# Group-norm statistics from every second stored row, token loads in seven parts, and new positions in the engines' orders

## The edit

The statistics are taken from the odd rows of `xpad` alone, on all 128 partitions: there the lower half holds the even rows of the image and the upper half the odd ones, so that the two halves together see every row once. Four instructions per image over seven rows each replace seven over eight rows. Four sign matrices (`part_sums`) join the four parts of a group (two row sets, two channels): the first gives the mean of means and of variances, the other three give signed sums of the means, whose squares add up to the variance between the parts. The zero border of `xpad` is written in the first turn alone. `x_tok` is loaded in seven parts, each with its own semaphore and its own position in SyncE's order, each waiting for the part of the turn before. Nearly all positions of all engines in the two tables are new; some steps (`route_d`, `sorted`) lie one turn earlier in the numbering.

```diff
@@ -95,151 +95,157 @@
...
     ("stats", tuple((i, k) for i in range(2) for k in range(4)), 0, dict(
-        dve=(17.52, 25.99, 29.83, 34.98, 38.52, 42.94, 45.01, 46.91,))),
+        dve=(17.52, 25.99, 30.966, 36.116, 39.061, 43.8, 46.146, 46.91,))),
     ("gs", ((),), 0, dict(
-        pe=(48.03,),
-        act=(3.75,),
-        dve=(49.74,))),
+        pe=(48.546,),
+        act=(5.292,),
+        dve=(48.569,))),
     ("norm", tuple((r,) for r in range(4)), 0, dict(
-        act=(55.26, 61.23, 78.96, 96.55,))),
+        act=(55.654, 60.615, 79.241, 83.629,))),
...
-    ("tok", ((),), 0, dict(
-        sp=(140.16,))),
+        pe=(57.716, 64.975, 84.715, 98.067, 105.215, 106.118, 131.344, 139.259,),
+        act=(61.397, 68.79, 87.972, 103.774, 114.176, 114.358, 148.567, 150.85,))),
+    ("tok", BATCHES, 0, dict(
+        sp=(133.409, 133.732, 141.671, 141.672, 141.684, 142.33, 147.642,))),
     ("yt", BATCHES, 0, dict(
-        pe=(151.55, 155.26, 156.93, 167.76, 171.89, 173.73, 178.35,),
-        dve=(164.35, 165.43, 168.95, 169.94, 175.83, 177.45, 180.76,))),
+        pe=(152.969, 152.974, 156.93, 166.921, 173.613, 177.566, 178.35,),
+        dve=(162.095, 162.534, 166.197, 169.94, 176.082, 177.45, 179.738,))),
...
     ("route_c", ((),), 1, dict(
-        dve=(150.68,))),
-    ("route_d", ((),), 2, dict(
-        dve=(0.41,))),
+        dve=(154.01,))),
+    ("route_d", ((),), 1, dict(
+        dve=(155.826,))),
     ("queue_a", ((),), 2, dict(
-        dve=(7.17,))),
+        dve=(6.007,))),
...
@@ -358,8 +364,7 @@
         before = sb("before", [128, 128])
         ones = sb("ones", [128, 128])
         head_mask = sb("head_mask", [128, 128])
-        pair_mean = sb("pair_mean", [128, 128])
-        pair_diff = sb("pair_diff", [128, 128])
+        part_sums = sb("part_sums", [128, 4, 128])
         ctx_m = sb("ctx_m", [128, 128])
         ctx_s = sb("ctx_s", [128, C])
         mix = ctx_m
@@ -372,8 +377,10 @@
         slot_row = sb("slot_row", [128, CHUNKS, CLASSES])
         slot_col = sb("slot_col", [128, CHUNKS])
         step_id = sb("step_id", [128, 1], I32)
-        bns = sb("bns", [128, 2, NB, 6])
-        gn = sb("gn", [128, 20])
+        bns = sb("bns", [128, 2, 4, 6])
+        gn = sb("gn", [128, 28])
+        gn_v, gn_r, gn_s = gn[:, 20:22], gn[:, 22:24], gn[:, 24:26]
+        gn_q = sb("gn_q", [128, 2, 3])
         kst = sb("kst", [128, NB])
         kred = sb("kred", [128, 3])
@@ -551,10 +559,10 @@
                     load_raw(0, 0, 1)
                     sp.wait_ge(S["consts_dve"], 3)
                     load_weights(0)
-                if name == "tok" and not (isinstance(n, int) and n == 0):
-                    sp.wait_ge(*at("xn_act", n, 0))
+                if name == "tok" and n > 0:
+                    sp.wait_ge(*at("xn_act", n - 1, a[0] + 1))
                     sp.sem_inc(S["loading"], 1)
-                    load_tok(n)
+                    load_tok(n, a[0])
                 if name == "raw_free":
                     i, part = a
                     if i == 0 or not isinstance(n, int) or n + 1 < PAIRS:
@@ -563,7 +571,8 @@
                         load_raw(n + i, 1 - i, part)
                     if n == 0 and a == (0, 1):
                         load_weights(1)
-                        load_tok(0)
+                        for b in range(NB):
+                            load_tok(0, b)
                         load_experts()
                     if n == 0 and a == (1, 1):
                         fill_first()
@@ -641,12 +650,10 @@
                 sp.dma_start(raw[0:TQ, r, 64:128], body[:, r]).then_inc(loaded, 16)
                 sp.dma_start(raw[2:TQ, r, 0:64], body[0:TQ - 2, r]).then_inc(loaded, 16)
 
-            def load_tok(n):
-                src = xp[row(n)]
-                if not isinstance(n, int):
-                    src = src.rearrange("o i m -> (o i) m")
-                src = src.rearrange("i (p j c) -> (i p) j c", p=64, c=C)
-                sp.dma_start(x_tok[:, :, :], src).then_inc(S["x_loaded"], 16)
+            def load_tok(n, b):
+                js = slice(JB * b, JB * b + JB)
+                src = xp[n].rearrange("i (p j c) -> (i p) j c", p=64, c=C)
+                sp.dma_start(x_tok[:, js, :], src[:, js, :]).then_inc(S[f"x_loaded{b}"], 16)
 
             def load_rows(k, count, tokens, w, rows_in, w_in):
                 first = sp.value_load(queue[0:1, k:k + 1], min_val=0, max_val=NO_BLOCK * BLK)
@@ -737,15 +744,16 @@
             const(pool.affine_select(out=hm, in_=hm, compare_op=ALU.is_ge, fill=0.0, base=GROUPS - 1,
                                      pattern=[[GROUPS, 16], [0, GROUPS]], channel_multiplier=-1))
 
-            const(pool.memset(pair_mean[:, :], 0.0))
-            const(pool.memset(pair_diff[:, :], 0.0))
-            for m, signs in ((pair_mean, (0.5, 0.5)), (pair_diff, (0.5, -0.5))):
-                for half in range(2):
-                    for u in range(2):
-                        v = m[64:128, 64 * half:64 * half + 64].rearrange("p (g u) -> p g u", u=2)
-                        const(pool.affine_select(out=v, in_=v, compare_op=ALU.not_equal, fill=signs[u], base=-u,
-                                                 pattern=[[-2, 32], [0, 2]], channel_multiplier=1))
-
+            const(pool.memset(part_sums[:, :, :], 0.0))
+            for m, signs in enumerate(((1, 1, 1, 1), (1, -1, 1, -1), (1, 1, -1, -1), (1, -1, -1, 1))):
+                for rows_of in range(2):
+                    for half in range(2):
+                        for u in range(2):
+                            v = part_sums[64 * rows_of:64 * rows_of + 64, m, 64 * half:64 * half + 64] \
+                                .rearrange("p (g u) -> p g u", u=2)
+                            const(pool.affine_select(out=v, in_=v, compare_op=ALU.not_equal,
+                                                     fill=0.25 * signs[2 * rows_of + u], base=-u,
+                                                     pattern=[[-2, 32], [0, 2]], channel_multiplier=1))
 
             const(pool.memset(ones[:, :], 1.0))
             const(pool.affine_select(out=before[:, :], in_=ones[:, :], compare_op=ALU.is_ge, fill=0.0, base=-1,
@@ -828,10 +836,10 @@
                     act.activation(ln_sq[:, :, :], (xc if layer == 0 else xn2)[:, js, :], ACT.Square) \
                         .then_inc(S["ln_act"], 1)
                 elif name == "norm":
-                    act.wait_ge(*at("gn_dve", n, 19))
+                    act.wait_ge(*at("gn_dve", n, 20))
                     r = a[0]
                     for i in range(2):
-                        scale, shift = gn[:, 14 + i:15 + i], gn[:, 16 + i:17 + i]
+                        scale, shift = gn_r[:, i:i + 1], gn_s[:, i:i + 1]
 
                         for h in ((slice(0, 128),) if r > 0 else (slice(64, 128), slice(0, 64))):
                             part = xpad[h, i, 14 * r + int(r == 0 and h.start == 0):14 * r + 14, 1:1 + HW]
@@ -995,8 +1003,8 @@
                                            ident[0:TQ, 0:TQ])
                 elif name == "gs":
                     pe.wait_ge(*at("gn_dve", n, 4))
-                    pe.matmul(dst[:, 0:4], pair_mean[:, :], gn[:, 0:4], start=True, stop=True)
-                    ins = pe.matmul(dst[:, 4:8], pair_diff[:, :], gn[:, 0:4], start=True, stop=True)
+                    for m in range(4):
+                        ins = pe.matmul(dst[:, 4 * m:4 * m + 4], part_sums[:, m, :], gn[:, 0:4], start=True, stop=True)
                 elif name == "cv":
                     b = a[0]
                     last_row = min(CROWS * b + CROWS, HW - 1)
@@ -1448,26 +1456,27 @@
                     for free in drained(n, *(("tx", i, grp) for grp in range(NB))):
                         dve.wait_ge(*free)
                     if k < 3:
-                        for r in range(3 * k, min(3 * k + 3, NB)):
-                            ins = dve.bn_stats(bns[:, i, r, :], xpad[:, i, ROWS * r:ROWS * r + ROWS, 1:1 + HW])
+                        for r in ((0, 1), (2,), (3,))[k]:
+                            ins = dve.bn_stats(bns[:, i, r, :], xpad[:, i, 14 * r + 1:14 * r + 14:2, 1:1 + HW])
                         if k == 2:
                             ins.then_inc(S["gn_dve"], 1)
                     else:
-                        dve.memset(xpad[:, i, :, 0:1], 0.0)
-                        dve.memset(xpad[:, i, :, PADW - 1:PADW], 0.0)
+                        if n == 0:
+                            dve.memset(xpad[:, i, :, 0:1], 0.0)
+                            dve.memset(xpad[:, i, :, PADW - 1:PADW], 0.0)
+                            dve.memset(xpad[:, i, HW:PADH, 1:1 + HW], 0.0)
                         dve.wait_ge(*at("gn_dve", n, 2 * i + 1))
-                        dve.memset(xpad[:, i, HW:PADH, 1:1 + HW], 0.0)
                         dve.bn_aggr(gn[:, 2 * i:2 * i + 2], bns[:, i, :, :].rearrange("p a b -> p (a b)")) \
                             .then_inc(S["gn_dve"], 1)
                 elif name == "gs":
```

(136 more changed lines are left out.)

38 lines of the change are left out of this document (17 added, 21 removed), and 4 rows, old and new, of the table pool.

## The computation

```python
x = x + conv_ref(_gn(x), kernel)           # x: (32, 56, 56, 64); 3x3 convolution, then relu
t = _to_tokens(x)
t = t + attn_ref(_ln_t(t), ...)            # linear attention, 8 heads
t = t + ffn_ref(_ln_t(t), ...)             # 8 experts, top 2 per token
...
def _gn(v, G=32, eps=1e-05):
    B_, H_, W_, C_ = v.shape
    g = v.reshape(B_, H_, W_, G, C_ // G)
    m = jnp.mean(g, axis=(1, 2, 4), keepdims=True)
    s = jnp.var(g, axis=(1, 2, 4), keepdims=True)
    return ((g - m) / jnp.sqrt(s + eps)).reshape(v.shape)
```

## Where the time went without the edit

| | |
|---|---|
| time before, median of 3 | 3026.66 us (3022.14 to 3030.12) |
| profiled execution, its own time | 3030.93 us |
| its span in the profile | 3029.2 us |
| PE busy | 2621.2 us (87%) |
| DVE busy | 2241.7 us (74%) |
| ACT busy | 1870.6 us (62%) |
| POOL busy | 1798.8 us (59%) |
| chain that ended last | DVE 33%, PE 31%, issue 13%, POOL 9%, ACT 9% |

### Profiler output for the unedited kernel

One profiled execution on the slowest core, in us unless ns is written; L12 is line 12 of the kernel. 1 busy time (PEld: TensorE's weight loads), 2 busy tenths in 40 slices (PEclk: granted clock), 3 DMA queues, 4 the chain that ended last, 5 costly groups with the idle time before them and its releaser, 6 DMA issues.

```text
span 3029.2 us, 59798 instructions
## 1 busy us (share of the span) xinstructions
PE 2621.2 (87%) x19582; PEld 1461.8 (48%) x19582; DVE 2241.7 (74%) x5086; ACT 1870.6 (62%) x3378; POOL 1798.8 (59%) x1781
## 2 busy tenths in 40 slices
PE   3786786889999999999999999999999977659996
PEld 2454454545454545454555544454545443226664
DVE  3588888887878888787979797878888876324443
ACT  2254353456767677676766676767676755537774
POOL 0014354537575757575757667575757575767776
PEclk7897887989999999999999999999999997979998
DMA  7924142241625343443535252625352422236662
GB/s 152 220 97 113 47 111 79 88 141 54 179 77 167 90 153 105 138 122 124 134 100 157 87 155 58 184 63 166 91 159 76 135 71 64 83 105 183 174 165 72
DMA packets 358050, 358.84 MB, mean 118 GB/s; under 512 B 247403, under 2 KB 273142, under 8 KB 351920
## 3 DMA queue, kind: packets, MB, share of 16 engines
q1 hardware_dynamic: 305776, 276.21, 34.2%
q0 software_dynamic: 51968, 78.81, 7.8%
HBM read 268.47 MB, written 151.99 MB: 139 GB/s over the span
## 4 chain that ended last, share of the span: by engine, by line
DVE 33%; PE 31%; issue 13%; POOL 9%; ACT 9%; SPq 3%; DMA 1%; POOLq 0%; DVEq 0%; ACTq 0%
PE psum L1007 9%; POOL out L795 7%; PE psum L1097 3%; PE psum L1030 3%; ACT xpad L838 3%; PE psum L1076 2%; POOL rows L789 2%; PE psum L1060 2%; PE psum L1106 2%; DVE QT L1348 2%; ACT h_sb L914 1%; DVE lnv L1277 1%; PE psum L1022 1%; DVE y_w L1582 1%; ACT xpad L863 1%
## 5 line engine op out<-in xcount | busy, mean ns | idle before, releaser
L789 POOL DMA_INDIRECT rows<-R,place_at x784 | 797.9, 1018 | 394.6 <-issue 276.1
L795 POOL DMA_INDIRECT out<-o_sb,xb x624 | 648.0, 1039 | 436.0 <-DVE o_sb L1588 235.8
L1007 PE MATMUL psum<-xpad,conv_w 128*64 128x392 f32 x3072 | 535.7, 500 | 23.9 <-ACT xpad L838 23.6
L914 ACT ACTIVATE h_sb<-psum,wb 128x512 f32<-128x512 f32 x624 | 394.5, 684 | 178.9 <-PE psum L1097 163.1
L1007 PEld LDWEIGHTS psum<-xpad,conv_w 128*64 128x64 f32 x3072 | 218.5, 137 | 333.0 <-issue 332.4
L1097 PE MATMUL psum<-xts,wb 64*128 64x512 f32 x1248 | 360.9, 655 | 20.2 <-ACT h_sb L914 19.9
L1106 PE MATMUL psum<-h_sb,wb 128*64 128x512 f32 x1248 | 326.5, 619 | 23.5 <-ACT h_sb L914 18.2
L771 POOL TENSOR_TENSOR QT<-QT,q_sum 112x512 f32<-112x512 f32 x112 | 120.9, 1094 | 282.1 <-DVE q_sum L1535 281.6
L795 POOL DMA_INDIRECT out<-o_sb,xpad x216 | 219.8, 1018 | 83.8 <-issue 69.8
L1030 PE MATMUL psum<-WT,conv_y 128*112 128x256 f32 x896 | 226.8, 391 | 30.6 <-DVE QT L1510 23.1
L863 ACT COPY xpad<-psum 128x448 f32<-128x448 f32 x224 | 135.9, 650 | 135.7 <-PE psum L994 134.0
(11 more groups left out here) (223 smaller groups left out, 5214.3 us busy)
## 6 DMA issues: line engine op xcount, KB each, us to landing
rows<-rows SPq DMA_DIRECT2D x236, 264.0 KB, 7.6
xb<-rows SPq DMA_DIRECT2D x156, 264.0 KB, 2.8
wb<-w_of SPq DMA_DIRECT2D x156, 258.5 KB, 3.3
R<-w_of SPq DMA_DIRECT2D x108, 258.5 KB, 2.9
x_tok<-in_x SPq DMA_DIRECT2D x16, 1568.0 KB, 6.6
raw<-in_x SPq DMA_DIRECT2D x32, 448.0 KB
xpad<-rows SPq DMA_DIRECT2D x108, 132.0 KB
raw<-in_x SPq DMA_DIRECT2D x32, 440.0 KB
```

Source lines behind the costliest of these rows:

```text
L789: pool.indirect_dma_start(rows[:, :], bass.IndirectOffsetOnAxis(ap=place_at[:, j:j + 1], axis=0), R[:, j, :], None) \
L795: pool.indirect_dma_start(out_rows, bass.IndirectOffsetOnAxis(ap=block_rows[:, t, COL_ID:COL_ID + 1].bitcast(U32), axis=0), tokens[:, t, : ...
L914: act.activation(h_sb[:, e, q, :], psum[:, HB0 + e, :], ACT.Gelu, bias=w2b[:, i, e, 2 * C + q:2 * C + q + 1]).then_inc(S["h_ready"], 1)
L1007: ins = pe.matmul(dst[64 * i:64 * i + 64, 0:CBL], conv_w[:, t, :], xpad[:, i, r0:r0 + CROWS, dx:dx + HW], start=(t == 0), stop=(t == 5))
```

## Timing with the edit

New time over old: 1.0032, so close to no change.

The changed kernel takes 3034.68 us (median of 9, 3032.5 to 3040.21) against 3026.5 us of the kernel before (median of 9): a ratio of 1.0032, 95% interval 1.0022 to 1.0042. It is slower by 0.3%.

A forecast was written before the change was run, and what follows sets the result against it. A loop of small hand-overs between PE, ACT and DVE was taken to set the end. DVE's 70 us saving over 16 turns, a little under half arriving (35 to 40 us), gave 2988 us, range 2945 to 3036 us.

The forecast's parts named there:

- the sum: DVE's statistics and memsets per turn: savings less added reduce, copy and two matmuls (under 0.6 us), net about 4.5 us.
- the gain that was forecast: Over the whole run: 35 to 40 us off the end, from 2 to 2.5 us a turn.
- the step that failed: From DVE's saving to the end: a little under half arrives, 2 to 2.5 us of about 4.5 us a turn.
- the estimate was 540 ns: DVE's statistics: eight instructions a turn over 392 elements at 540 ns each, 4.3 us, replacing fourteen of 612 ns, 8.6 us.
- the 70 us of the estimate: DVE's work over 16 turns: about 4.5 us less a turn, 70 us in all.
- The way to the other side that was named: Hand-overs in the new order: one more wait of 1 to 2 us per turn, ending near 3045 us; slower: 0.16.
- The seven token loads: Before the token addition: little help, as 40.6 of 43.4 us idle were put down to PE, 1.8 to a remote signal.

## Afterwards

### Why the prediction was wrong

The prediction was 2988 us, faster by 1.3%. Measured were 3034.68 us, slower by 0.3% (ratio 1.0032, 1.0022 to 1.0042). The cause has two main parts, each shown by a run: the sign matrices, built at the start, cost about 12 us, and POOL's queue kept a turn with expert blocks at 161.2 us, so that what DVE saves there did not come off it.

*First, a cost that the sum did not contain.* The prediction listed as added a short reduce, a longer copy and two small matmuls, under 0.6 us a turn. It left out the building of the sign matrices on POOL at the start: 32 selects, 18.3 us, in place of 8 with 4.4 us, in front of constants for which TensorE's first transposes wait. These started at 24.39 us instead of 12.21 us. With the same instructions put behind the other constants the kernel took 3021.62 us instead of 3034.68 us. These 13 us (11.8 us when each is taken against the kernel before in its own series) are more than the whole loss of 8.2 us; without them the change made no measurable difference (0.9993, 0.9983 to 1.0002), and still not the gain that was forecast.

*Second, the step that failed: that a little under half of what DVE saves, 2 to 2.5 us a turn, reaches the end.* DVE did lose work: the statistics went from 126.2 to 68.3 us, at 557 ns each (the estimate was 540 ns), and the durations of all its instructions by 66.0 us, close to the 70 us of the estimate. But the multiplication of the attention's queries Q, for which DVE makes the factors, is POOL's, and POOL works through its queue in order: in a turn with expert blocks some 55 scatters (the pair's rows and those of finished blocks, which POOL issues as DMAs) stand in front of it, one every 1.3 us. Before the change POOL reached Q 74.5 us after the end of the routing, 3 us behind DVE (71.5 us). After it DVE was ready at 70.7 us and POOL at about 75.1 us. So a saving on DVE in that stretch could only become a wait: DVE's idle time for POOL's multiplications of Q went from 8.6 to 21.7 us in the whole run. The shortest turn stayed at 161.2 us. With four of the 49 row scatters of a pair left out, the changed kernel took 2994.93 us, its turn 159.2 us with the same busy time on TensorE, DVE and ACT, DVE's idle time for Q fell to 2.1 us, and POOL's share of the chain that ended last went from 22% back to 10%: that run shows that POOL's queue held the turn. The kernel before with the same four left out took 3003.99 us and 160.4 us a turn. With POOL's queue shortened the change is thus worth 9 us, in spite of its start; the turn is 1.2 us shorter, which is still only half of the forecast 2 to 2.5 us. Of the 46.7 us between forecast and result, the start accounts for about 12 us and the new order of the engines for about 6 us; ten turns that did not get 2 to 2.5 us shorter are another 20 to 25 us. This sum is an estimate, and the remaining 4 to 9 us are not assigned.

*What misled.* The chain of waits before showed statistics on DVE, and that was taken to mean that time taken from them comes off the turn. But of the 8.6 us of statistics in a turn only 1.6 us, three instructions in one place, stood on that chain; elsewhere DVE had room, 4.16 us idle for TensorE just before the factors of Q, and the 3.6 us by which it was less busy in a turn made the first factors only 0.8 us earlier. And the chain names the one path that ended last. POOL, with 9% of it over the run, nothing of it in the ten turns in the middle, and 107 of 160 us busy, looked idle enough, but its busy time does not count the 0.30 us of issue between two scatters (29 us for the 97 scatters of a turn), nor its waits in the middle of a queue that cannot be reordered. A path that is 3 us behind does not show in a chain and yet takes over as soon as the first is shortened. In the turns without expert blocks, which have 34 scatters ahead of Q, the saving did arrive: Q came about 4 us earlier, and the first four turns after the first routing, three of them without blocks, took 557.4 us instead of 565.2 us.

*The way to the other side that was named* was a new order that costs one wait of 1 to 2 us a turn and ends near 3045 us. It is partly right. With the old positions of all engines the new statistics took 3028.42 us, so the new order costs about 6 us. What it costs is not a wait on top of the forecast gain, however: the old order did not bring that gain either. (It too had the sign matrices in front; without their 12 us it would be near 3016 us, an estimate that no run tried.) In seven of ten turns with the new order (five of ten with the old one, one of ten in the kernel before) TensorE's granted clock went to 1.2 GHz for 3.4 us or twice that, each turn so becoming 1.4 to 3.1 us longer than 161.2 us. TensorE had waited 1.5 to 1.9 us for DVE's context matrix, work behind the late Q, in each of the ten turns, but three of them had no drop. With four scatters less, and Q 3 us earlier, that wait fell to 0.3 to 0.7 us and one such turn in ten was left. That the late Q brings the drops about is one reading, and it is not shown: in the changed kernel two of the three turns with Q at 73.9 to 74.1 us had a drop, and five of the seven with Q at 75.0 to 75.3 us. No run changed the clock alone.

*The seven token loads* were expected to help little. Of the idle time before the token addition, 1.8 us in the whole run had been put down to a remote signal; after the change that entry is gone, and 42.5 of 43.1 us are put down to TensorE. No run put the loads back alone, so what they are worth to the end stays open.

### What to carry to other kernels

When a profile shows one engine on the chain, look at the in-order queues that end at the same place: at the first instruction that needs both, write down when each side is ready, and count a saving only up to the distance between the two. Count what an instruction queue occupies from the start of one instruction to the start of the next, not its busy time. And price the one-time constants of a change where they stand: if the first instruction of another engine waits for a counter over all of them, new ones belong at the end.

### What the hardware showed that was not expected

A scatter issued by POOL does not always take the same time. Over the turns from 700 to 2400 us of the kernel before, the issues that overlapped no DVE operation with two operands in SBUF (`TENSOR_TENSOR` or `SCALAR_TENSOR_TENSOR`, at least 128 elements a partition) took 0.98 us on average, and none of 512 was longer than 1.15 us; of 379 that overlapped such operations for more than 0.3 us, 138 were longer than 1.15 us (1.11 us on average). After the change 193 of 395 were (1.15 us on average), none of 463 otherwise. So the length of POOL's queue goes with what DVE does beside it, and the change made it longer: with the new statistics and the old positions of all engines, the scatters ahead of Q took 1.060 us each instead of 1.032 us, and Q came at 76.2 instead of 74.5 us. With the new positions it was 1.040 us, for one scatter fewer, and mostly 75.1 us.

The Trainium skill, "SBUF — State Buffer", section "Who interferes with whom", says that a DVE instruction with two SBUF inputs contends with a GpSimd instruction that reads SBUF; these scatters take their row numbers from SBUF, and the counts above agree. The same section says that in a probe `tensor_tensor` did not stall a DMA as `tensor_copy` did, and infers as the reason that descriptor generation needs the write interface, which `tensor_tensor` leaves free; here the issues of indirect scatters were longer beside two-operand operations, and the measurement decides.

The start of the kernel is as dear as any other place: the first transposes moved by 11.6 us with the build of the sign matrices, the median time by 13.1 us (11.8 us against the kernel before in each series, give or take some 4 us), so that most of it was not made up in the 3000 us between.
